# Preparing weights in pieces: the opening of a gated cross-attention block with a routed feed-forward

## What was changed

M alone is made before the queries, from Wq in four quarters instead of two halves, with the turning of x after its sixth head. The keys of batch 0 are loaded ahead of Wv, Wo and the feed-forward weights, and their high halves and masks are made in the last four heads of M. N is made in eight pairs of heads among the queries of heads 6 to 13, with its low half on GpSimd in place of VectorE; ScalarE evicts each pair twice, as a high half and in float32. Of the 21 first maxima, 15 stand among the queries, as soon as their query tile is whole. The first scores wait no more for w1, w3 and w2. These are cut into 12 parts (880 columns each of w1 and w3, four or three tiles of 256 of w2), and each part takes two slots at chunks 8 to 11 of batches 1 to 6 of group 0: a scaling pass of ScalarE in the first, and a pass for the high half and GpSimd's subtraction for the low half in the second. w1 and w3 had their low halves from VectorE and GpSimd before. The float32 weights are loaded through a new staging tile in batches 0, 4, 5 and 7. Tanh of the gates and the wait for the late constants are moved too.

```diff
+PART = HID // 2
+PART_SLOTS = [(i, k) for i in range(1, GB - 1) for k in range(8, NC)]
+X_AFTER = 5
+FIRST_AFTER = [4, 6, 8, 11, 13, 15, 15]
+N_AFTER = 6
+N_PAIRS = H // 2
...
+        parts = [(w1_f[:, k, at], [w[:, k, at] for w in w1_hl], 1) for k in range(KD) for at in halves_of]
+        parts += [(w3_f[k][:, at], [w[:, k, at] for w in w3_hl], 2 + k) for k in range(KD) for at in halves_of]
+        parts += [(w2_f[:, t0:t1, :], [w[:, a * (NH // 2) + t0:a * (NH // 2) + t1, :] for w in w2_hl], 4 + 2 * a)
+                  for a in range(2) for t0, t1 in ((0, 4), (4, 7))]
...
+            between = {0: weights, 4: weights_w3, 5: lambda: weights_w2(0), 7: lambda: weights_w2(1)}
...
# GpSimd
+            def weights(i, k):
+                if (i, k) == PART_SLOTS[0]:
+                    pool.wait_ge(n_ready, N_PAIRS)
...
+                n, step = divmod(PART_SLOTS.index((i, k)), 2)
+                if step == 1 and n < N_PARTS:
+                    raw, (hi, lo), _ = parts[n]
+                    pool.wait_ge(w_hi_ready, n + 1)
+                    nc.gpsimd.tensor_tensor(lo, raw, hi, ALU.subtract).then_inc(w_ready, 1)
...
+                    if g == 0 and (i, k) in PART_SLOTS:
+                        weights(i, k)
...
-            for n, (w_f, tiles) in enumerate(w2_parts):
-                pool.wait_ge(w2_hi, n + 1)
-                nc.gpsimd.tensor_tensor(w2_hl[1][:, tiles, :], w_f, w2_hl[0][:, tiles, :], ALU.subtract
-                                        ).then_inc(w2_ready, 1)
+            split_ct(0, 0)
+            for m in range(N_PAIRS):
+                hi, lo = n_pair(m)
+                pool.wait_ge(n_f_ready, m + 1)
+                nc.gpsimd.tensor_tensor(lo, n_f(m), hi, ALU.subtract).then_inc(n_ready, 1)
+            split_c(0, 0)
...
# ScalarE
+            def weights(i, k):
+                n, step = divmod(PART_SLOTS.index((i, k)), 2)
+                if n < N_PARTS:
+                    raw, (hi, lo), loads = parts[n]
+                    if step == 0:
+                        act.wait_ge(raw_in, loads * 16)
...
+                        nc.scalar.activation(raw, raw, ACT.Copy, scale=WS).then_inc(w_scaled, 1)
+                    else:
+                        act.wait_ge(w_scaled, n + 1)
+                        nc.scalar.activation(hi, raw, ACT.Copy).then_inc(w_hi_ready, 1)
...
# TensorE
+            turn = 0
+            for h in range(H):
+                queries(0, range(h, h + 1), tokens=xt_hl)
+                for t in range(NQ):
+                    if FIRST_AFTER[t] == h:
+                        pe.wait_ge(q_hi_ready, -(-(t + 1) * 128 // T))
+                        for s in range(NSEG):
+                            turn += 1
+                            take("seg", s * NQ + t, 0, -1, 1, -1, 0, turn, start=True)
+                m = h - N_AFTER
+                if 0 <= m < N_PAIRS:
...
+                    for a in range(2):
+                        mm = nc.tensor.matmul(o_ps[:, m % 2, a * D:(a + 1) * D], wv_f[:, m, :], wo_f[:, 2 * m + a, :],
+                                              start=True, stop=True)
+                    mm.then_inc(n_made, 1)
...
-            pe.wait_ge(w1_ready, 1)
-            pe.wait_ge(w3_ready, 1)
-            pe.wait_ge(w2_ready, 2)
-            pe.wait_ge(zeroed, N_ZERO)
-            pe.wait_ge(late_consts_in, 64)
+            pe.wait_ge(zeroed, 3)
+            pe.wait_ge(n_f_ready, N_PAIRS)
             scores(0, 0, 0, 0, True, lambda: None)
```

More of the change, by code:

```diff
@@ L117, in build @@
         n_hl = [sb(f"n_{p}", [128, H, D], F16) for p in ("hi", "lo")]
-        w1_hl = [sb(f"w1_{p}", [128, KD, NH * 128], F16) for p in ("hi", "lo")]
-        w3_hl = [sb(f"w3_{p}", [128, KD, NH * 128], F16) for p in ("hi", "lo")]
+        w13 = sb("w13", [128, 2, 2, KD, NH * 128], F16)
+        w1_hl = [w13[:, 0, p, :, :] for p in range(2)]
+        w3_hl = [w13[:, 1, p, :, :] for p in range(2)]
         w2_both = sb("w2_both", [128, 2, NH, D], F16)
         w2_hl = [w2_both[:, p, :, :] for p in range(2)]
+        stage = sb("stage", [128, NH // 2 * D], F32)
         gate_sb = sb("gate_sb", [128, KD, E], F32)
@@ L195, in build @@
         wk_in = sem("wk_in")
-        wq_in = [sem(f"wq_in{i}") for i in range(2)]
+        wq_in = [sem(f"wq_in{i}") for i in range(4)]
         wv_in = sem("wv_in")
         wo_in = [sem(f"wo_in{i}") for i in range(2)]
-        w1_in = sem("w1_in")
-        w3_in = sem("w3_in")
-        w2_in = sem("w2_in")
         zeroed = sem("zeroed")
         zeroed_dve = sem("zeroed_dve")
-        zeroed_w2 = sem("zeroed_w2")
+        tail_zeroed = sem("tail_zeroed")
         mix_made = sem("mix_made")
@@ L207, in build @@
         mix_used = sem("mix_used")
[L208 to L215, removed]
         th_ready = sem("th_ready")
         gates_ready = sem("gates_ready")
+        gates_here = sem("gates_here")
+        raw_in = sem("raw_in")
+        w_scaled = sem("w_scaled")
+        w_hi_ready = sem("w_hi_ready")
+        w_ready = sem("w_ready")
+        n_made = sem("n_made")
+        n_hi_ready = sem("n_hi_ready")
+        n_f_ready = sem("n_f_ready")
+        n_ready = sem("n_ready")
         ct_in = sem("ct_in")
@@ L277, in build @@
         room1 = q_all[:].rearrange("p b u q -> p (b u q)").bitcast(F32)
-        room2 = keys[:].rearrange("p u n -> p (u n)").bitcast(F32)
+        room2 = w13[:].rearrange("p w u k n -> p (w u k n)").bitcast(F32)
         room3 = w2_both[:].rearrange("p u t n -> p (u t n)").bitcast(F32)
-        room4 = p_hl[:].rearrange("p u v q -> p (u v q)").bitcast(F32)
         wq_f = room1[:, 0:H * D].rearrange("p (h n) -> p h n", h=H)
@@ L285, in build, with m_ps, n_pair, n_f @@
         w1_f = room3[:, 0:KD * HID].rearrange("p (k n) -> p k n", k=KD)
[L286 to L291, removed]
+        w3_f = [stage[:, 0:HID], room3[:, NH * D // 2:NH * D // 2 + HID]]
+        w2_f = stage[:, :].rearrange("p (t n) -> p t n", t=NH // 2)
+        halves_of = (slice(0, PART), slice(PART, HID))
+        parts = [(w1_f[:, k, at], [w[:, k, at] for w in w1_hl], 1) for k in range(KD) for at in halves_of]
+        parts += [(w3_f[k][:, at], [w[:, k, at] for w in w3_hl], 2 + k) for k in range(KD) for at in halves_of]
+        parts += [(w2_f[:, t0:t1, :], [w[:, a * (NH // 2) + t0:a * (NH // 2) + t1, :] for w in w2_hl], 4 + 2 * a)
+                  for a in range(2) for t0, t1 in ((0, 4), (4, 7))]
+        N_PARTS = len(parts)
+        PARTS_OF_W1, PARTS_OF_STAGE, PARTS_OF_W2A = 4, 6, 10
         banks = [sc_ps[0][:, 0, :], sc_ps[0][:, 1, :], sc_ps[1][:, 0, :], sc_ps[1][:, 1, :]]
         ROOT_AT, TURN_X_AT, LOGITS_AT = 2, 5, 9
-        W1_AT, W3_AT = 3, (8, 12)
         a_banks = [a_ps[:, 0, :], a_ps[:, 1, :]]
         ffn_bank = [o_ps[:, 1, :]]
[L301 to L313, removed]
+        N_CONSTS = 2
+        N_ZERO = 6
+        def m_ps(h):
+            return banks[h % 4][:, 0:2 * 128].rearrange("p (k n) -> p k n", k=KD)
+        def n_pair(m):
+            return [n_[:, 2 * m:2 * m + 2, :].rearrange("p h n -> p (h n)") for n_ in n_hl]
+        def n_f(m):
+            return p_f[:, m % 2, 0:2 * D]
         def turns_before(g, i):
@@ L344, in _ @@
             sp.dma_start(wk_f, wkT.rearrange("h e n -> e h n")).then_inc(wk_in, 16)
-            for part in range(2):
-                heads = slice(part * (H // 2), (part + 1) * (H // 2))
+            for part in range(4):
+                heads = slice(part * (H // 4), (part + 1) * (H // 4))
                 sp.dma_start(wq_f[:, heads, :], wqT[heads].rearrange("h e n -> e h n")).then_inc(wq_in[part], 16)
[L348 to L367, removed]
+                if part == 0:
+                    sp.dma_start(id_sb[:, :], ident).then_inc(id_in, 16)
+            sp.dma_start(gates_in[:, 0:1], g_xattn.partition_broadcast(128)).then_inc(gates_here, 16)
@@ new lines, in _, with weights @@
+            sp.dma_start(gates_in[:, 1:2], g_ffn.partition_broadcast(128)).then_inc(gates_here, 16)
+            def weights():
+                sp.dma_start(low_rows[:, :], low).then_inc(consts_in, 16)
+                sp.dma_start(pick_sb[:, :, :], pick).then_inc(consts_in, 16)
+                sp.dma_start(wv_f, wvT.rearrange("h e n -> e h n")).then_inc(wv_in, 16)
+                for part in range(2):
+                    heads = slice(part * (H // 2), (part + 1) * (H // 2))
+                    sp.dma_start(wo_f[:, heads, :], wo[heads].rearrange("h e n -> e h n")).then_inc(wo_in[part], 16)
+                sp.dma_start(w1_f, w1.rearrange("(k p) n -> p k n", k=KD)).then_inc(raw_in, 16)
+                sp.dma_start(expand_sb[:, :], expand).then_inc(late_consts_in, 16)
+                sp.dma_start(before_sb[:, :], before).then_inc(late_consts_in, 16)
+                sp.dma_start(gate_sb[:, :, :], gateT.rearrange("(k p) e -> p k e", k=KD)).then_inc(late_consts_in, 16)
+                sp.dma_start(bias_sb[:, :], rbias.partition_broadcast(128)).then_inc(late_consts_in, 16)
+                sp.wait_ge(raw_in, 16)
```

(188 more changed lines are left out.)

4 lines of the change are left out of this document (removed).

## What the kernel has to compute

```python
# x [32, 56, 256], ctx [32, 1500, 128], all float32
x = x + tanh(g_xattn) * xattn(layernorm(x), ctx, mask)
x = x + tanh(g_ffn) * ffn(layernorm(x))

# xattn: 16 heads, 8 key/value heads, head size 128
q = text @ Wq; k = ctx @ Wk; v = ctx @ Wv          # k, v repeated for pairs of heads
out = softmax(where(mask, q @ k.T / sqrt(128), -inf)) @ v
return out @ Wo

# ffn: 8 experts of 176, best 2 per token by sigmoid score + bias, and a shared part of 352
h = silu(X @ W1) * (X @ W3)
return gated sum over experts of h @ W2 + silu(X @ sw1.T) * (X @ sw3.T) @ sw2.T
```

## Where the time went without the edit

| | before |
|---|---|
| median of 3 runs | 1613.3 us |
| the profiled execution's own time | 1612.01 us |
| its span | 1610.3 us |
| TensorE (PE) busy | 1526.5 us, 95% |
| VectorE (DVE) busy | 1208.1 us, 75% |
| ScalarE (ACT) busy | 991.8 us, 62% |
| GpSimd (POOL) busy | 974.5 us, 61% |
| share of PE in the chain that ended last | 82% |
| mean granted clock of TensorE | 0.988 of full speed |

### One profiled run, no edit

One profiled execution on the slowest core, in us unless ns is written; L12 is line 12 of the kernel. 1 busy time (PEld: TensorE's weight loads), 2 busy tenths in 40 slices (PEclk: granted clock), 3 DMA queues, 4 the chain that ended last, 5 costly groups with the idle time before them and its releaser, 6 DMA issues.

```text
span 1610.3 us, 35933 instructions
## 1 busy us (share of the span) xinstructions
PE 1526.5 (95%) x15036; PEld 1145.2 (71%) x15036; DVE 1208.1 (75%) x2664; ACT 991.8 (62%) x1409; POOL 974.5 (61%) x490
## 2 busy tenths in 40 slices
PE   6799999999999999999999999999999999999978
PEld 5377777775667777786567777778566777777645
DVE  6788888845888888873788888884578888887255
ACT  5677777765157777774317777776414777777311
POOL 0588888861048888893007888887102888888300
PEclk9799999999999999999999999999999999999979
DMA  9112222211012222231002222221100222220000
GB/s 326 57 56 65 59 75 59 71 30 44 1 36 64 67 69 56 56 68 51 6 1 67 56 62 61 75 59 33 56 1 24 61 70 65 71 56 19 7 0 12
DMA packets 85186, 87.45 MB, mean 54 GB/s; under 512 B 58656, under 2 KB 76288, under 8 KB 85024
## 3 DMA queue, kind: packets, MB, share of 16 engines
q1 hardware_dynamic: 79456, 79.65, 18.0%
q10 hardware_dynamic: 5568, 5.51, 1.2%
HBM read 70.46 MB, written 1.84 MB: 45 GB/s over the span
## 4 chain that ended last, share of the span: by engine, by line
PE 82%; DVE 10%; ACT 3%; issue 2%; DMA 1%; POOL 0%; POOLq 0%; DVEq 0%; SPq 0%
PE o_ps L1058 27%; PE sc_ps L1036 24%; PE sc_ps L959 14%; PE a_ps L1010 7%; PE a_ps L959 4%; DVE sc_ps L790 2%; ACT p_f L530 2%; DVE xn L733 2%; DVE o_f L772 1%; PE o_ps L1010 1%; PE a_ps L1014 1%; DMA p_f<-in_x 1%; DVE stats L695 1%; PE sc_ps L974 1%; DVE xn L708 1%
## 5 line engine op out<-in xcount | busy, mean ns | idle before, releaser
L428 POOL TENSOR_TENSOR p_hl<-p_f,p_hl 125x896 f16<-125x896 f32 x384 | 720.3, 1890 | 441.6 <-ACT p_f L530 438.2
L1058 PEld LDWEIGHTS o_ps<-keys,p_hl 125*128 125x128 f16 x9216 | 546.9, 97 | 88.6 <-POOL p_hl L428 21.1
L1058 PE MATMUL o_ps<-keys,p_hl 125*128 125x129 f16 (+4 forms) x9216 | 577.2, 213 | 11.7 <-ACT o_f L542 7.6
L1036 PE MATMUL sc_ps<-q_all,keys 128*125 128x448 f16 x2304 | 543.5, 357 | 14.3 <-ACT p_f L530 14.3
L790 DVE SCALAR_TENSOR_TENSOR sc_ps<-sc_ps,mask_c,shift_b 125x896 f32<-125x896 f32 x384 | 444.2, 1157 | 96.2 <-PE sc_ps L1036 84.4
L525 ACT ACTIVATE p_hl<-sc_ps 125x896 f16<-125x896 f32 x384 | 352.2, 917 | 257.5 <-DVE sc_ps L790 257.4
L733 DVE CUSTOM_DVE_ANT_0 xn<-a_ps,mask_b 128x500 f32<-128x500 f32 x609 | 395.1, 673 | 73.2 <-PE a_ps L1010 50.2
L1036 PEld LDWEIGHTS sc_ps<-q_all,keys 128*125 128x125 f16 x2304 | 296.2, 137 | 124.4 <-ACT p_f L530 25.9
L530 ACT ACTIVATE p_f<-sc_ps 125x896 f32<-125x896 f32 x384 | 351.0, 914 | 0.0
L1010 PE MATMUL a_ps<-keys,q_all 128*128 128x500 f16 x609 | 230.4, 380 | 7.2 <-DVE maxes L733 2.8
L634 ACT ACTIVATE p_f<-sc_ps 128x448 f32<-128x448 f32 x56 | 30.4, 543 | 198.3 <-PE sc_ps L959 198.3
(11 more groups left out here) (141 smaller groups left out, 1286.2 us busy)
## 6 DMA issues: line engine op xcount, KB each, us to landing
ct_f<-in_ctxT SPq DMA_DIRECT2D x32, 750.0 KB, 4.2
c_f<-in_ctx SPq DMA_DIRECT2D x32, 750.0 KB
mask_u<-in_maskT SPq DMA_DIRECT2D x32, 187.5 KB
q_all<-in_wqT SPq DMA_DIRECT2D x2, 1024.0 KB, 9.3
keys<-in_wo SPq DMA_DIRECT2D x2, 1024.0 KB, 10.8
p_f<-in_x ACTq DMA_DIRECT2D x4, 448.0 KB, 3.7
xg<-in_x ACTq DMA_DIRECT2D x4, 448.0 KB, 3.6
out<-xg ACTq DMA_DIRECT2D x4, 448.0 KB, 3.2
```

What stands on the lines that cost most here:

```text
L428: nc.gpsimd.tensor_tensor(p_hl[0:SP, k % NPB, 1, :], p_f[0:SP, k % 2, :], p_hl[0:SP, k % NPB, 0, :], ALU.subtract).then_inc(p_ready, 1)
L1036: mm = nc.tensor.matmul(sc_ps[k % 2][0:SP, a, 0:HALF], ct[u][kp][:, keys_k], q_all[:, b % GB, qp, a * HALF:(a + 1) * HALF], start=n_pass = ...
L1058: mm = nc.tensor.matmul(o_ps[:, bank, at:at + c1 - c0], p[:, q], cv[u][0:SP, k, c + c0:c + c1], start=k == 0 and t in (0, 3) and n == 0, s ...
```

## Measured

The edit hardly moved the run time (-0.46%).

The kernel after took 1607.47 us (median of 6 runs, 1605.02 to 1608.34) and the kernel before, beside it on the same chip, 1614.46 us (6 runs). The ratio is 0.9954, with an interval of 0.9944 to 0.9965: faster, by about 7 us, where 13 had been forecast.

What follows compares the result with a forecast made beforehand. The prediction took TensorE to bound the kernel, busy in 95% of the span. It summed -14 us for the opening, -1 for the first scores and +2 for the late slots to -13, giving 1600 us, range 1593 to 1606.

Steps and rivals of the forecast that it cites:

- the forecast 14 us: Opening: first scores at about 59 us instead of 72.86, 14 us earlier.
- the first query at 19 us: Opening: products start near 7.5 us; 10 us of them and 1.5 us for x give queries from 19 us.
- some 5 of waiting for VectorE: Among the first queries: TensorE waits some 5 us for VectorE, which has 9.2 us of queries and 13.6 of maxima.
- the forecast's 1600: Whole kernel: predicted time of 1600 us, range 1593 to 1606.
- 4 us of maxima and 2 of shift: After the last query, at 53 us: six remaining maxima take 4 us and the shift 2, scores at about 59 us.
- 1 us for a warm TensorE: First scores: they took 2.48 us after TensorE's thin work and should give back 1 us.
- The late slots: Late in first-group batches: twelve parts, each two ScalarE passes and one GpSimd subtraction, charged 2 us in all.
- The forecast's way to the other side: Late parts: GpSimd's backlog holds TensorE 3 us at each of twelve, 36 us against 15 gained, 1634 us; slower 0.03.

## Looking back

### Why the prediction was right in direction and wrong in size

**The main cause of the gain** is that the preparation of w1, w3 and w2 no longer stands in the opening. With it alone taken out of the kernel before (the weight tiles filled by transfers of a constant), the first scores start at 67.18 us instead of 72.86, 5.7 of the 9.05 us that the change won there, and the kernel took 0.9969 of the time of before (0.9952 to 0.9987). In the kernel before the chain ran through three of its passes, 3.04 us and 3.02 us of ScalarE and 3.83 us of VectorE. They are worth less than their sum of 9.9 us, because TensorE can make four heads of queries ahead in its banks. It waited only 3.5 us for them, and after that wait it ran for 3.4 us at half clock (1.2 of 2.4 GHz). The chain of the kernel before, and TensorE's wait in its first 75 us:

```profile
34.04 3.04 ACT w_hi L655
37.10 3.83 DVE w_lo L941
...
49.63 3.02 ACT w_hi L661
```

```profile
PE sc_ps L959 <- DVE q_all L722: 3.5, 1, 3.5
```

The other 3.4 us (67.18 to 63.81) are the balance of all the other moves together, and no run parts them: the earlier start of the queries, Wv times Wo among them, and the maxima. The first query starts 11.8 us earlier, of which 6.9 are Wv times Wo, which now comes behind it; that leaves 4.9 us, by this estimate, for the earlier start. The maxima among the queries bring nothing, as the run with all of them behind shows (first scores at 64.36 us, and 64.39 in the kernel after beside it).

**Why only 9 of the forecast 14 us came in the opening.** The prediction took the first query at 19 us, and it is at 18.11. That step held, with the first products at 8.38 instead of 7.5 us and less time from there to the queries (9.7 us instead of 11.5). It then charged "some 5 of waiting for VectorE", and this is the step that failed. From the first query at 18.11 to the end of the last near 56.15 us are 38.0 us. Of these 18.2 are the 96 query matmuls at a pitch of 0.19, 6.9 are Wv times Wo and 3.1 are 15 maxima at 0.21. So 9.8 us are waiting, where 5 had been charged. Five times 1.46 to 1.51 us of it, 7.4 in all, is the third maximum of a group, which has to wait for one of only two banks; 1.2 us is the wait for the first query's eviction (its copy out of TensorE's bank), behind the masks, the keys and a table load of 1.28 us on ScalarE. The other 1.2 us the trace does not list as waits. The prediction had put the waiting down to VectorE's load, with all 21 maxima in this stretch. Only 15 are there, and VectorE is busy for 19.3 of the 38.1 us: what TensorE waits for is the order of the work and the two banks, which the prediction did not count.

With at most two maxima behind each head, the kernel took 1599.56 us, 7.9 below the kernel after run beside it, and the first scores start at 57.31 us, 7.1 earlier; the waits for maxima fall from 9.4 to 2.6 us. So the places of the maxima alone are worth as much as the forecast was off (7.5 us). That this time is also the forecast's 1600 is in part luck, as other terms of it were off too. With all maxima set behind the queries the kernel took 1606.77 us, the time of the kernel after. So the waits eat all that the maxima's new place hides.

The Trainium skill, in "ScalarE: Activation LUTs", section "What ACT_TABLE_LOAD costs", gives about 1283 ns for the load itself. The trace agrees, with 1.28 us. In the kernel before this load stood in the chain as well, at 26.71 us.

**After the last query** the prediction charged 4 us of maxima and 2 of shift. Measured were 7.7 us, from 56.15 to 63.81: it left out the eviction of the last query by ScalarE and VectorE (1.2 us), and negation, shift and their rows take 2.6 instead of 2.

**The first scores give back nothing much.** The prediction credited 1 us for a warm TensorE. They took 2.25 us where they took 2.48. TensorE still had little to do ahead of them, busy for 4.0 of the 8 us from 56 to 64 us, where its granted clock was 0.71 of full speed, and it ran at half clock from 64 to 66 us. In steady batches they take 1.2.

**The late slots**, where ScalarE and GpSimd now prepare the weights in twelve parts, were charged 2 us and cost 0.7, which is the right mechanism with too large a size. Most of the passes fall into idle time. GpSimd, busy 62% of the span, catches up on most of its backlog before the weighted sum, three chunks later, asks for it. Three chunks lose 0.09, 0.19 and 0.42 us, each behind a batch with such parts. At the first and the last of them the trace shows TensorE waiting for GpSimd's low half (0.2 us at two loads of weights, 0.27 at a matmul), which GpSimd made behind a part's subtraction; at the second it marks no wait. The forecast's way to the other side, with TensorE held 3 us by each part, did not occur.

**The clock took 1.7 us of the lead in the profiled execution.** Past the opening, TensorE ran at half clock for 3.4 us at the first feed-forward, right after it had waited for VectorE twice, 1.89 and 0.72 us. The first trace of the kernel before has the same two waits and no half clock; a second trace of it has the half clock at the same place, and again in the second group. So it differs from one execution to the next in an unchanged kernel, is worth 1.5 to 1.7 us each time, and is no part of the change. It is the rule rather than the exception: of all nine traces only the first one of the kernel before lacks it at the first feed-forward.

The spans of the second trace of the kernel before and of a second trace of the kernel after, each with two such stretches, are 1613.2 and 1605.0 us, 8.2 apart. That agrees with 8.4 to 9.05 us won up to the first scores, less 0.7 for the slots. The medians differ by 7.0 and the interval of the ratio holds 5.6 to 9.0 us. What remains of the difference was not traced further.

### What to carry to other kernels

A stage to which work from another is moved has its own banks and orders. Count how many results of the moved work can stand at once, and put no more of it in one place of an engine's order than there are free banks, or what follows it waits for the slowest reader. One maximum too many in a row, five times, cost as much as the change gained. Large one-time passes belong behind the first point at which the bounding engine can run steadily, cut to the idle time of the engines that make them. Here the same passes cost 5.7 us in the opening and 0.7 us in pieces, late.

### What was not expected of the hardware

- GpSimd's filling of a tile held up VectorE in SBUF (the on-chip memory that both work in). In the kernel before with its weight tiles filled by GpSimd, a VectorE instruction on 112x4 float32 took 1.63 us instead of 0.17 and ended at 9.97 us, as a fill did at 9.94. The first of four subtractions of 112x256 float32 took 2.68 us and ended at 13.13 us, as the next fill did at 12.99; the four took 3.87 us, and 1.38 without the fills. The Trainium skill, in "SBUF — State Buffer", section "Who interferes with whom", says of the port pair that VectorE and GpSimd share that, against a VectorE instruction in a two-port mode, the one that starts first has the pair for its whole instruction and the other one blocks. The trace agrees with such a hold: both instructions end within 0.15 us of the fill's end. That they run in a two-port mode is not shown by a run here.
- An unchanged kernel shows TensorE at half clock in one execution and at full clock in another, at the same instructions after the same waits of 1.89 and 0.72 us (0.54 and 1.00 over the same 3.4 us). Two traces of one execution each can so differ by 1.5 to 1.7 us at a stage without any change behind it.
